# Expert stage of a decoder layer: first tiles at fixed places, one tile fewer, a turn's two layers alternating by unit

## Chip, cores and metric

One core of one Trainium2 chip. The metric is the device time of one execution in microseconds; the kernel before takes 400.27 us (median of 3 runs, 400.13 to 400.67). Its engines are named as in the profile: PE (matmul; PEld its weight loads), DVE (VectorE), ACT (ScalarE), POOL (GpSimd), SP (SyncE, which here only issues transfers). All data is float32, but for a few helpers.

## What is computed

4096 tokens of 128 numbers pass through windowed attention, cross attention with a top-6 mask, and then an expert layer, each followed by a residual sum and a normalisation. The part that matters here:

```python
aff = x @ centroids.T
eid = argmax(aff, axis=-1)                      # one of 8 experts for each token
alpha = sigmoid(sum(x * centroids[eid]))
xn = (x - mu) * rsqrt(var + EPS)
xln = xn * ln_g[eid] + ln_b[eid]
for e in range(8):
    h = relu(xln @ w1[e] + b1[e])               # 128 -> 512
    ffn = ffn + onehot[:, e:e+1] * (h @ w2[e] + b2[e])
out = layernorm(x + (x + alpha * ffn))
```

## The kernel before

The attention part handles the tokens in 16 pairs of tiles of 128 tokens, in a software pipeline of 7 stages (`turn`, 22 turns). Its last stage writes each token's row (128 numbers, gate, token number, mean, reciprocal deviation) to the DRAM tensor `slots`, by an indirect transfer of POOL, into the region of the token's expert (L481). Each region is filled from its start, and its last tile is padded with rows whose token number is out of range: SP and ACT load each expert's first free row into a register and store one tile of pad rows there (`pad_regions`, L296).

Then DVE makes the table (L896 to L931): how many tiles each expert fills, and for each of 40 tiles (`TILES` = 32 + 8, as many as there can be) its expert and its row in `slots`; tiles that no expert needs point to a tile of pad rows. Two words hold it: `row_code` for SP, one entry for a pair of tiles, and `round_code`, one entry for two turns with the experts of four pairs, three bits each.

The expert stage runs over 20 pairs of tiles (units u = 0 and 1, different experts in general), in a pipeline of 4 stages. `expert_turn(i)` is written once for each engine; in turn i it does, for both units, `scale` for pair i, `hidden` for pair i - 1, `result` for pair i - 2 and `store` for pair i - 3. `pipeline` (L278) writes 6 turns out, then loops over rounds of two turns (`Fori`, turns 6 to 19), and writes the last 3 out.

- SP (L375): loads pair i's two tiles into `g_in`, after POOL and DVE have read the pair two before.
- DVE (L935): `g_norm` (L942), `y_sb` = result plus bias (L952), `g_out` = final normalisation (L959), `zz` = residual sum (L967), its statistics (L971) and their aggregate (L979), `g_ln_t` = expert's scale and shift (L985); each step for unit 0, then for unit 1.
- PE (L1220): result matmuls with `w2` (L1233, 4 for a unit, two passes each), hidden matmuls with `w1` (L1243), transposes of `g_norm` (L1250).
- ACT (L667): the reciprocal deviation of the result (L673, L675), relu of the hidden layer (L686), a copy of the expert's `w1` (L664).
- POOL (L499): token numbers `g_tok` (L508), two indirect stores of the results (L514), copies of the input rows `g_two` and `g_cols` (L523, L524).

The engines wait for each other by semaphores. An expert's number comes from the round's word: `value_load` at the start of each round (L293), then shifts for each number (L294, `compute_val`). DVE, PE and ACT do this; POOL needs no expert. A wait for an operation of the same engine is written too, since the engine does not order its reads behind its writes: `zz` waits for `y_sb`, the statistics for `zz`, the aggregate for the statistics.

## Time and profile before

| | |
|---|---|
| time, median of 3 runs | 400.27 us |
| the profiled execution's own time | 400.47 us |
| its span, first to last instruction | 398.7 us |
| PE busy | 326.8 us (82%) |
| DVE busy | 314.7 us (79%) |
| ACT busy | 256.3 us (64%) |
| POOL busy | 155.8 us (39%) |
| first load of the expert stage issued | 286.87 us |
| last store issued | 390.16 us |

Times in the trace count from the span's start; the execution's own time is 1.8 us longer than its span. Busy shares are means over parts of different kind: attention fills the first 280 us, the expert stage the last 110. Within a stage it is the waits, and what ends them, that tell which engine sets the pace. A row whose idle time ends by "issue" waited for nothing that the profile shows: the engine's own register, branch and semaphore instructions ran.

### The profile page before, as it was taken

What the parts mean: (1) busy time and instruction counts of PE and PEld (TensorE: products, weight loads), DVE (VectorE), ACT (ScalarE), POOL (GpSimd) and SP (SyncE); (2) the same over time, 40 slices, a digit from 0 to 9 for tenths busy, and PEclk for the clock granted to TensorE, in tenths of its full rate; (3) what the DMA queues carried; (4) which work ended last, traced back from release to release, by engine and by line L of the source; (5) the groups of instructions that cost most, each with busy time, mean ns of one, the idle gap of its engine ahead of it and who ended that gap; (6) DMA issues with size and microseconds to landing.
All of it is one profiled execution on the core that took longest, in us unless ns stands there. A gap on an engine that the chain in (4) does not pass through costs nothing. (4 is left out here: it accounts for less than half of the span.)

```text
span 398.7 us, 13210 instructions
## 1 busy us (share of the span) xinstructions
PE 326.8 (82%) x3364; PEld 243.3 (61%) x3396; DVE 314.7 (79%) x1550; ACT 256.3 (64%) x747; POOL 155.8 (39%) x364
## 2 busy tenths in 40 slices
PE   4568999999999999999999987774099999899930
PEld 3435576676675665665675654452089888888820
DVE  0458799999999999999999988634558888888850
ACT  1435777677687677678678766431139888888830
POOL 5611221441441441451351342121234777667661
PEclk9988999999999999999999999865569999999985
DMA  3121111111233233133133101000211212121100
GB/s 102 52 55 40 29 47 43 46 52 40 53 105 94 57 102 99 50 102 104 47 102 82 42 23 28 8 15 14 81 44 44 60 53 59 48 58 55 40 20 0
DMA packets 36272, 21.90 MB, mean 55 GB/s; under 512 B 5177, under 2 KB 34169, under 8 KB 36234
## 3 DMA queue, kind: packets, MB, share of 16 engines
q1 hardware_dynamic: 33316, 16.91, 16.4%
q0 software_dynamic: 2304, 4.27, 3.2%
q8 instruction: 16, 0.26, 0.3%
q10 hardware_dynamic: 614, 0.28, 0.2%
q14 instruction: 22, 0.18, 0.2%
HBM read 12.37 MB, written 5.39 MB: 45 GB/s over the span
## 5 line engine op out<-in xcount | busy, mean ns | idle before, releaser
L728 DVE MAX8 top<-bank_s 128x8 f32<-128x64 f32 x512 | 69.8, 211 | 7.9 <-PE bank_s L1010 7.9
L553 ACT ACTIVATE p_t<-bank_s 128x1024 f32<-128x1024 f32 x32 | 32.8, 1024 | 37.7 <-PE bank_s L1046 37.7
L686 ACT ACTIVATE h_t<-bank_s,par_t 128x128 f32<-128x128 f32 x160 | 43.6, 381 | 18.6 <-PE bank_s L1243 18.6
L481 POOL DMA_INDIRECT slots<-rows,slot x32 | 31.7, 990 | 56.2 <-DVE slot L870 51.3
L514 POOL DMA_INDIRECT out<-g_out,g_tok x40 | 39.9, 998 | 21.3 <-POOL g_tok L508 10.3
L459 POOL CAST parts<-top 128x16 bf16<-128x16 f32 x32 | 6.5, 202 | 105.3 <-DVE top L728 105.3
L1243 PE MATMUL bank_s<-g_ln_t,w_own 128*128 128x128 f32 x320 | 41.5, 285 | 0.6 <-DVE g_ln_t L985 0.5
L1243 PEld LDWEIGHTS bank_s<-g_ln_t,w_own 128*128 128x128 f32 x320 | 38.9, 199 | 2.5 <-issue 1.6
L734 DVE TENSOR_TENSOR out_of<-bank_s,top 128x1024 bf16<-128x1024 f32 x32 | 39.0, 1217 | 0.4
L1010 PE MATMUL bank_s<-k_diag,qx_t 64*64 64x512 f32 x256 | 36.4, 640 | 3.1 <-DMA k_diag<-kx_t 3.1
L1046 PEld LDWEIGHTS bank_s<-ident,prob 128*128 128x128 f32 x256 | 28.3, 144 | 16.0 <-ACT prob L559 15.6
L559 ACT ACTIVATE prob<-bank_s 128x1024 f32<-128x1024 f32 x32 | 32.6, 1019 | 5.9 <-PE bank_s L1037 5.5
L1046 PE MATMUL bank_s<-ident,prob 128*128 128x128 f32 x256 | 35.5, 283 | 0.3
L1233 PE MATMUL bank_v<-w_sb,h_t 128*128 x160 | 23.7, 293 | 5.4 <-ACT h_t L686 5.4
L664 ACT ACTIVATE w_own<-w_sb 128x512 f32 x40 | 23.8, 673 | 6.4 <-DVE round_code L930 6.4
L942 DVE TENSOR_SCALAR g_norm<-g_in 128x128 f32<-128x128 f32 x40 | 17.4, 511 | 11.2 <-issue 6.8
L1233 PEld LDWEIGHTS bank_v<-w_sb,h_t 128*128 128x128 f32 x160 | 20.5, 197 | 8.6 <-issue 8.5
L1175 PE MATMUL bank_s<-x_t,wqkv_sb 128*128 128x256 f32 x64 | 19.0, 421 | 5.2 <-ACT x_t L624 2.7
L1095 PE MATMUL bank_s<-p_t,v_diag 128*32 128x64 f32 x1024 | 18.4, 226 | 5.3 <-ACT p_t L553 5.2
L1095 PEld LDWEIGHTS bank_s<-p_t,v_diag 128*32 128x32 f32 x1024 | 16.2, 114 | 8.8 <-issue 8.8
L1233 PE MATMUL bank_c<-w_sb,h_t 128*128 x160 | 21.6, 278 | 0.0
L523 POOL TENSOR_TENSOR g_two<-g_in 128x128 f32<-128x128 f32 x40 | 16.3, 407 | 12.6 <-DMA g_in<-slots 6.8
(189 smaller groups left out, 789.4 us busy)
## 6 DMA issues: line engine op xcount, KB each, us to landing
k_diag<-kx_t SPq DMA_DIRECT2D x128, 32.0 KB, 2.0
w_sb<-in_L_ffn_w SPq DMA_DIRECT2D x16, 256.0 KB, 2.7
g_in<-slots SPq DMA_DIRECT2D x40, 66.0 KB, 1.8
x_in<-in_x SPq DMA_DIRECT2D x16, 128.0 KB, 2.8
c_in<-in_ctx SPq DMA_DIRECT2D x16, 128.0 KB, 2.1
out<-g_out,g_tok POOLq DMA_INDIRECT x40, 2.2
slots<-rows,slot POOLq DMA_INDIRECT x32, 2.3
b_sb<-in_L_ffn_b SPq DMA_DIRECT2D x8, 64.0 KB, 3.5
```

The costliest lines, as they stand in the source:

```text
L481: pool.indirect_dma_start(out=slots[:], out_offset=bass.IndirectOffsetOnAxis(ap=slot[:, u:u + 1], axis=0), in_=rows[:, u, :], in_offset=No ...
L514: pool.indirect_dma_start(out=out, out_offset=bass.IndirectOffsetOnAxis(ap=g_tok[:, 1 - odd, u:u + 1], axis=0), in_=g_out[:, 1 - odd, u, : ...
L553: act.activation(p_t[:, u].rearrange("p j q -> p (j q)"), bank_s[:, 2 * u:2 * u + 2, :].rearrange("p b n -> p (b n)"), ACT.Copy).then_inc( ...
L559: act.activation(prob[:, u].rearrange("p h k -> p (h k)"), bank_s[:, 2 * u:2 * u + 2, :].rearrange("p b n -> p (b n)"), ACT.Exp, scale=flo ...
L686: act.activation(h_t[:, u, P * k:P * k + P], bank_s[:, u, P * k:P * k + P], ACT.Relu, bias=b1_t[:, bass.ds(own[u] * FC + k, 1)]).then_inc( ...
L728: last = dve.max(top8[:, u, h, :], bank_s[:, 2 * u + h // (HEADS // 2), SEQ * (h % (HEADS // 2)):SEQ * (h % (HEADS // 2)) + SEQ])
L734: dve.tensor_tensor(out_of[:, u], of_unit(u), top8[:, u, :, TOP - 1:TOP].to_broadcast([P, HEADS, SEQ]), ALU.is_lt).then_inc(out_done[u], 1)
L1010: last = nc.tensor.matmul(bank_s[SEQ * q:SEQ * q + SEQ, 2 * u + c, :], qx_t[half, 1 - odd, P * u + SEQ * q:P * u + SEQ * q + SEQ], k_diag[ ...
L1046: last = nc.tensor.transpose(bank_s[:, 2 * u + j // 4, P * (j % 4):P * (j % 4) + P], flat[:, P * j:P * j + P], ident[:])
L1095: last = nc.tensor.matmul(bank_s[32 * t:32 * t + 32, 2, at:at + SEQ], v_diag[:, odd, 2 * u + q, 4 * b + t, :], p_t[:, u, 4 * b + t, SEQ * ...
L1233: last = nc.tensor.matmul((bank_v, bank_c)[u][:, 0:D], h_t[:, u, P * k:P * k + P], w2_sb[:, bass.ds(own[u], 1), D * k:D * k + D].rearrange ...
L1243: last = nc.tensor.matmul(bank_s[:, u, P * k:P * k + P], w1_own[:, u, P * k:P * k + P], g_ln_t[:, u, :], start=True, stop=True)
```

## The change

- **First tiles fixed.** Pairs 0 to 3 are now the first tiles of the eight experts (pair n: experts 2n and 2n + 1), whose rows and experts are constants. Their loads wait for the scatters, not for the table. So that each region has a whole first tile, SP stores pad rows over all eight first tiles in the fifth attention turn (before the scatters, which wait for them), and the pads at the regions' ends go to row 128 of the region or later. The table lists only the other 32 tiles (`EXTRAS`). All eight end pads are issued by ACT, behind the copies of the first pair's `w1`; SP waits for them ahead of pair 4.
- **No tile forty.** Unit 1 of pair 19 is left out from the hidden layer on (`units`): 32 extra tiles would need 4096 tokens in whole tiles beyond the first ones, so the last can't be used.
- **Turn staggered.** PE alternates by unit: hidden of unit 0, result of unit 0, transposes, hidden of unit 1, result of unit 1. ACT and DVE follow. On DVE unit 0's chain from `y_sb` to the aggregate runs in one piece in the turn; unit 1's `y_sb` and `zz` stand at the turn's end and its statistics in the next turn. ACT makes unit 0's deviation at the end of the turn of its result, unit 1's in the next.
- **Register words at first use.** The round's word is loaded where the first expert number of a turn is needed, and not at all in turns 0 to 3.
- **Twice buffered.** `h_t` (relu) and `g_ln_t` (turned rows) get a second buffer by turn, and the waits that the single ones needed go back by one pair.
- POOL takes the tokens behind the stores in the turns that load no more pairs.

### How it moves instructions

DVE, a loop turn that loads no word, before, from the first y_sb (`g_mv` are the aggregates):

```order
L952 TENSOR_TENSOR y_sb<-bank_v,b_sb 128x128
L952 ISA [waits y_ps1,zz_done1]
L952 TENSOR_TENSOR y_sb<-bank_c,b_sb 128x128
L262 ISA
L959 TENSOR_SCALAR g_out<-zz,g_mv,g_rstd 128x128 [waits grstd_done0,stored00]
L959 TENSOR_SCALAR g_out<-zz,g_mv,g_rstd 128x128 [waits grstd_done1,stored01]
L967 SCALAR_TENSOR_TENSOR zz<-y_sb,g_cols,g_two 128x128 [waits y_done0,res_done0,gout_done0]
L967 SCALAR_TENSOR_TENSOR zz<-y_sb,g_cols,g_two 128x128 [waits y_done1,res_done1,gout_done1]
L971 BN_STATS g_stats<-zz 128x6 [waits zz_done0,s_consts]
L971 BN_STATS g_stats<-zz 128x6 [waits zz_done1,s_consts]
L975 REGISTER_ALU x3
L979 BN_AGGR g_mv<-g_stats 128x2 [waits gbn_done0,s_consts]
```

The same place in the changed kernel, from the statistics of unit 1 of the pair before:

```order
L1003 BN_STATS g_stats<-zz 128x6 [waits zz_done1,s_consts]
L1005 BN_AGGR g_mv<-g_stats 128x2 [waits gbn_done1,s_consts]
L266 ISA
L1011 TENSOR_SCALAR g_out<-zz,g_mv,g_rstd 128x128 [waits grstd_done0,stored00]
L314 REGISTER_ALU x4
L991 ISA [waits y_ps0,zz_done0]
L991 TENSOR_TENSOR y_sb<-bank_v,b_sb 128x128
L997 SCALAR_TENSOR_TENSOR zz<-y_sb,g_cols,g_two 128x128 [waits y_done0,res_done0,gout_done0]
L1003 BN_STATS g_stats<-zz 128x6 [waits zz_done0,s_consts]
L1005 BN_AGGR g_mv<-g_stats 128x2 [waits gbn_done0,s_consts]
L1011 TENSOR_SCALAR g_out<-zz,g_mv,g_rstd 128x128 [waits grstd_done1,stored01]
L314 REGISTER_ALU x3
```

What was interleaved by unit now follows itself: each of the three operations behind y_sb waits for the one ahead of it, and two groups of register instructions (L314, the experts' numbers) stand between operations.

DVE at the start of the loop's round, before:

```order
L284 ISA
L293 TENSOR_LOAD round_code
L293 ISA x2
L262 REGISTER_ALU
L941 ISA [waits gt_ps0]
L942 TENSOR_SCALAR g_norm<-g_in 128x128 [waits g_arrived00]
```

and the place of the load in the changed kernel:

```order
L1011 TENSOR_SCALAR g_out<-zz,g_mv,g_rstd 128x128 [waits grstd_done0,stored10]
L305 ISA
L305 TENSOR_LOAD round_code
L305 ISA x2
L314 REGISTER_ALU x4
L990 REGISTER_ALU [waits zz_done0]
L991 ISA [waits y_ps0]
L991 TENSOR_TENSOR y_sb<-bank_v,b_sb 128x128
```

The load moved from ahead of g_norm to between g_out and y_sb of unit 0.

POOL in the last three turns of the changed kernel (before, a g_tok stood ahead of each of the first two pairs of stores, and the last pair had two):

```order
L553 DMA out<-g_out,g_tok 4096x128 [waits gout_done0,tok_done,s_consts]
L553 DMA out<-g_out,g_tok 4096x128 [waits gout_done1,tok_done,s_consts]
L544 CAST g_tok<-g_cols 128x2 [waits res_done0,stored01,res_done1,stored00,s_consts]
L553 DMA out<-g_out,g_tok 4096x128 [waits gout_done0,tok_done,s_consts]
L553 DMA out<-g_out,g_tok 4096x128 [waits gout_done1,tok_done,s_consts]
L544 CAST g_tok<-g_cols 128x2 [waits res_done0,stored11,res_done1,stored10,s_consts]
L553 DMA out<-g_out,g_tok 4096x128 [waits gout_done0,tok_done,s_consts]
```

The tokens of a pair, which wait for earlier stores to land, moved behind the stores of the pair before. POOL's loop turns are unchanged.

### The diff, cut to its core

```diff
+EXTRAS = TILES - EXPERTS
+FIRST = EXPERTS // 2
+FIRST_ROUNDS = FIRST // 2
-        g_ln_t = sb("g_ln_t", [P, 2, P])
+        g_ln_t = sb("g_ln_t", [P, 2, 2, P])
-        h_t = sb("h_t", [P, 2, F])
+        h_t = sb("h_t", [P, 2, 2, F])
...
         def round_experts(eng, r):
 
-            code = eng.value_load(round_code[0:1, bass.ds(r, 1)], min_val=0, max_val=2 ** (8 * E_BITS) - 1)
-            return lambda odd, stage, u: (code >> (E_BITS * (2 * (stage + 1 - odd) + u))) & (EXPERTS - 1)
+            if isinstance(r, int) and r < FIRST_ROUNDS:
+                return lambda odd, stage, u: 2 * (2 * r + odd - stage) + u
+            held = []
+
+            def expert(odd, stage, u):
+                if not held:
+                    if nth(r, FIRST_ROUNDS):
+                        eng.wait_ge(table_done, 2)
+                    held.append(eng.value_load(round_code[0:1, bass.ds(r, 1)], min_val=0, max_val=2 ** (8 * E_BITS) - 1))
+                return (held[0] >> (E_BITS * (2 * (stage + 1 - odd) + u))) & (EXPERTS - 1)
+
+            return expert
+
+        def held_by(eng, experts):
+
+            for e in experts:
+                if not isinstance(e, int):
+                    eng.compute_val(e)
+            return experts
...
+        def units(n):
+
+            return range(1) if nth(n, EPAIRS - 1) else range(2)
...
-                    sp.dma_start(slots[EXPERTS * REGION:EXPERTS * REGION + P, :], pad_rows[:]).then_inc(padded, 16)
+                    for e in range(EXPERTS + 1):
+                        sp.dma_start(slots[e * REGION:e * REGION + P, :], pad_rows[:]).then_inc(padded, 16)
...
-            pad_regions(sp, range(0, EXPERTS // 2))
+            def load_first(n, odd):
+                if n == 0:
+                    sp.wait_ge(padded, 16 * (EXPERTS + 1))
+                    sp.wait_ge(scattered, 16 * 2 * PAIRS)
+                for u in range(2):
+                    after(sp, norm_done[u], n - 1)
+                    after(sp, res_done[u], n - 1)
+                    at = (2 * n + u) * REGION
+                    sp.dma_start(g_in[:, odd, u, :], slots[at:at + P, :]).then_inc(g_arrived[odd][u], 16)
+            for n in range(FIRST):
+                load_first(n, n % 2)
...
-                    sp.wait_ge(padded, 16 * (EXPERTS + 1))
-                    sp.wait_ge(scattered, 16 * 2 * PAIRS)
+                    sp.wait_ge(padded, 16 * (2 * EXPERTS + 1))
...
             def expert_turn(i, on, odd, expert):
+                def take_tokens():
...
+                if result and scale:
+                    take_tokens()
                 if store:
-                    for u in range(2):
+                    for u in units(d):
...
+                if result and not scale:
+                    take_tokens()
...
-            pad_regions(act, range(EXPERTS // 2, EXPERTS))
-            act.wait_ge(table_done, 2)
             act.wait_ge(expert_in, EXPERT_IN)
             def own_weights(n, u, expert):
...
             def expert_turn(i, on, odd, expert):
                 scale, hidden, result, store = on
-                a, b, d = i, i - 1, i - 3
-                if store:
-                    for u in range(2):
-                        act.wait_ge(gmv_done[u], d + 1)
-                        act.activation(g_lnv[:, u:u + 1], g_mv[:, u, 1:2], ACT.Ln, bias=EPS).then_inc(glnv_done[u], 1)
-                        act.wait_ge(glnv_done[u], d + 1)
-                        act.activation(g_rstd[:, u:u + 1], g_lnv[:, u:u + 1], ACT.Exp, scale=-0.5).then_inc(grstd_done[u], 1)
+                a, b, c, d = i, i - 1, i - 2, i - 3
+                def result_deviation(u, pair):
+                    act.wait_ge(gmv_done[u], pair + 1)
+                    act.activation(g_lnv[:, u:u + 1], g_mv[:, u, 1:2], ACT.Ln, bias=EPS).then_inc(glnv_done[u], 1)
+                    act.wait_ge(glnv_done[u], pair + 1)
+                    act.activation(g_rstd[:, u:u + 1], g_lnv[:, u:u + 1], ACT.Exp, scale=-0.5).then_inc(grstd_done[u], 1)
                 if hidden:
-                    own = [expert(odd, 1, u) for u in range(2)]
-                    for e in own:
-                        act.compute_val(e)
+                    own = held_by(act, [expert(odd, 1, u) for u in range(2)])
                 for u in range(2):
-                    if hidden:
-                        after_alone(act, (y_ps[u], b),
+                    if hidden and u in units(b):
+                        after_alone(act, (y_ps[u], b - 1),
                                          (h_ps[u], b + 1))
                         for k in range(FC):
-                            act.activation(h_t[:, u, P * k:P * k + P], bank_s[:, u, P * k:P * k + P], ACT.Relu,
+                            act.activation(h_t[:, 1 - odd, u, P * k:P * k + P], bank_s[:, u, P * k:P * k + P], ACT.Relu,
                                            bias=b1_t[:, bass.ds(own[u] * FC + k, 1)]).then_inc(ht_done[u], 1)
-                if scale:
-                    for u in range(2):
+                    if scale and not nth(a, 0):
                         own_weights(a, u, expert(odd, 0, u))
+                    if u == 0 and store and 1 in units(d):
+                        result_deviation(1, d)
+                if result:
+                    result_deviation(0, c)
+            for u in range(2):
+                own_weights(0, u, u)
+            pad_regions(act, range(EXPERTS))
...
+                def ended(u):
+                    after(dve, zz_done[u], c)
+                    dve.wait_ge(y_ps[u], c + 1)
+                    dve.tensor_tensor(y_sb[:, u, :], (bank_v, bank_c)[u][:, 0:D],
+                                      b2_sb[:, bass.ds(own[u], 1), :].rearrange("p e f -> p (e f)"),
+                                      ALU.add).then_inc(y_done[u], 1)
+                    after(dve, gout_done[u], c)
+                    dve.wait_ge(res_done[u], c + 1)
+                    dve.wait_ge(y_done[u], c + 1)
+                    dve.scalar_tensor_tensor(out=zz[:, u, :], in0=y_sb[:, u, :], scalar=g_cols[:, odd, u, GATE - D:GATE - D + 1],
+                                             in1=g_two[:, odd, u, :], op0=ALU.mult, op1=ALU.add).then_inc(zz_done[u], 1)
+                def result_statistics(u, pair):
+                    after_alone(dve, (zz_done[u], pair + 1))
+                    dve.bn_stats(g_stats[:, u, :], zz[:, u, :]).then_inc(gbn_done[u], 1)
+                    after_alone(dve, (gbn_done[u], pair + 1))
+                    dve.bn_aggr(g_mv[:, u, :], g_stats[:, u, :]).then_inc(gmv_done[u], 1)
+                def normalised(u):
+                    after(dve, stored[1 - odd][u], 16 * (d >> 1))
+                    dve.wait_ge(grstd_done[u], d + 1)
+                    dve.tensor_scalar(g_out[:, 1 - odd, u, :], zz[:, u, :], g_mv[:, u, 0:1], g_rstd[:, u:u + 1],
+                                      ALU.subtract, ALU.mult).then_inc(gout_done[u], 1)
                 if scale:
                     for u in range(2):
                         after(dve, gt_ps[u], a)
                         dve.wait_ge(g_arrived[odd][u], 16 * ((a >> 1) + 1))
                         dve.tensor_scalar(g_norm[:, u, :], g_in[:, odd, u, 0:D], g_in[:, odd, u, MEAN:MEAN + 1],
                                           g_in[:, odd, u, RSTD:RSTD + 1], ALU.subtract, ALU.mult).then_inc(norm_done[u], 1)
+                if store:
+                    if 1 in units(d):
+                        result_statistics(1, d)
+                    normalised(0)
                 if result:
...
+                    own = held_by(dve, [expert(odd, 2, u) for u in range(2)])
+                    ended(0)
+                    result_statistics(0, c)
+                if store and 1 in units(d):
+                    normalised(1)
                 if scale:
-                    normed = [expert(odd, 0, u) for u in range(2)]
-                    for e in normed:
-                        dve.compute_val(e)
-                if result:
-                    for u in range(2):
-                        after_alone(dve, (gbn_done[u], c + 1))
-                        dve.bn_aggr(g_mv[:, u, :], g_stats[:, u, :]).then_inc(gmv_done[u], 1)
-                if scale:
-                    for u in range(2):
-                        after(dve, h_ps[u], a)
+                    normed = held_by(dve, [expert(odd, 0, u) for u in range(2)])
+                    for u in range(2):
+                        after(dve, h_ps[u], a - 1)
                         dve.wait_ge(gt_ps[u], a + 1)
-                        dve.tensor_scalar(g_ln_t[:, u, :], bank_s[:, 2 + u, 0:P], g_t[:, bass.ds(normed[u], 1)],
+                        dve.tensor_scalar(g_ln_t[:, odd, u, :], bank_s[:, 2 + u, 0:P], g_t[:, bass.ds(normed[u], 1)],
                                           b_t[:, bass.ds(normed[u], 1)], ALU.mult, ALU.add).then_inc(gt_done[u], 1)
+                if result and 1 in units(c):
+                    ended(1)
...
                for u in range(2):
...
-                    if hidden:
+                    if hidden and u in units(b):
                         after(pe, ht_done[u], FC * b)
                         pe.wait_ge(gt_done[u], b + 1)
                         pe.wait_ge(w1_done[u], b + 1)
                         for k in range(FC):
                             last = nc.tensor.matmul(bank_s[:, u, P * k:P * k + P], w1_own[:, u, P * k:P * k + P],
-                                                    g_ln_t[:, u, :], start=True, stop=True)
+                                                    g_ln_t[:, 1 - odd, u, :], start=True, stop=True)
                         last.then_inc(h_ps[u], 1)
...
+                    if result and u == 0:
+                        own = held_by(pe, [expert(odd, 2, v) for v in range(2)])
+                    if result and u in units(c):
+                        after(pe, y_done[u], c)
+                        for k in range(FC):
+                            pe.wait_ge(ht_done[u], FC * c + k + 1)
+                            last = nc.tensor.matmul((bank_v, bank_c)[u][:, 0:D], h_t[:, odd, u, P * k:P * k + P],
+                                                    w2_sb[:, bass.ds(own[u], 1), D * k:D * k + D].rearrange("p e d -> p (e d)"),
+                                                    start=(k == 0), stop=(k == FC - 1))
+                        last.then_inc(y_ps[u], 1)
+                    if scale and u == 0:
+                        for v in range(2):
+                            after(pe, gt_done[v], a)
+                            pe.wait_ge(norm_done[v], a + 1)
+                            nc.tensor.transpose(bank_s[:, 2 + v, 0:P], g_norm[:, v, :], ident[:]).then_inc(gt_ps[v], 1)
```

Where a step only has another place now, the lines taken out are left out; they stand in the functions above.

## Rows read from the trace of the kernel before

**Rows 1.** order of time of POOL: start us, us, instruction, [idle before <-releaser].

```profile
303.21 1.01 POOL L514 DMA_INDIRECT out<-g_out,g_tok  x1 [3.97 <-DVE g_out L959]
...
349.59 1.01 POOL L514 DMA_INDIRECT out<-g_out,g_tok  x1 [0.67 <-POOL g_tok L508]
...
381.86 1.01 POOL L514 DMA_INDIRECT out<-g_out,g_tok  x1 [0.67 <-POOL g_tok L508]
```

**Rows 2.** order of time of DVE: turns 3, 14, 19 and 21.

```profile
300.45 0.35 DVE L942 TENSOR_SCALAR g_norm<-g_in 128x128 f32<-128x128 f32 x1 [0.29 <-issue]
...
351.16 1.23 DVE L942 TENSOR_SCALAR g_norm<-g_in 128x128 f32<-128x128 f32 x2 [0.82 <-issue]
...
373.76 0.59 DVE L942 TENSOR_SCALAR g_norm<-g_in 128x128 f32<-128x128 f32 x2
...
377.29 0.73 DVE L985 TENSOR_SCALAR g_ln_t<-bank_s,par_t 128x128 f32<-128x128 f32 x2
...
382.72 0.29 DVE L952 TENSOR_TENSOR y_sb<-bank_v,b_sb 128x128 f32<-128x128 f32 x1 [0.96 <-issue]
```

**Rows 3.** groups by line, 300 to 372: count | busy us, mean ns.

```profile
L942 DVE TENSOR_SCALAR g_norm<-g_in 128x128 f32<-128x128 f32 x32 | 14.7, 548 | 7.0 <-issue 6.5 <-DMA g_in<-slots 0.6
L959 DVE TENSOR_SCALAR g_out<-zz,g_mv,g_rstd 128x128 f32<-128x128 f32 x32 | 12.6, 432 | 0.3 <-ACT g_rstd L675 0.3
...
L967 DVE SCALAR_TENSOR_TENSOR zz<-y_sb,g_cols,g_two 128x128 f32<-128x128 f32 x32 | 9.6, 339 | 0.0
L971 DVE BATCH_NORM_STATS2 g_stats<-zz 128x6 f32<-128x128 f32 x30 | 7.1, 275 | 0.0
L952 DVE TENSOR_TENSOR y_sb<-bank_v,b_sb 128x128 f32<-128x128 f32 x16 | 4.5, 282 | 0.2 <-issue 0.2
...
L979 DVE BATCH_NORM_AGGREGATE g_mv<-g_stats 128x2 f32<-128x6 f32 x30 | 4.2, 182 | 0.9
```

**Rows 4.** order of time of DVE, a dependent pair in the last attention turns.

```profile
272.98 0.42 DVE L848 TENSOR_TENSOR z<-bank_b,x_kept 128x256 f32<-128x256 f32 x1 [2.54 <-PE bank_b L1167]
273.51 0.49 DVE L703 BATCH_NORM_STATS2 stats<-z 128x6 f32<-128x128 f32 x2
```

**Rows 5.** the chain of waits near the end: start us, us, what.

```profile
377.74 0.31 DVEq L293
378.08 0.19 DVEq L293
```

**Rows 6.** order of time of all engines, the step into the expert stage.

```profile
281.26 3.73 ACTq L301 DMA_DIRECT2D slots<-pad_rows  x4
...
282.31 0.96 POOL L481 DMA_INDIRECT slots<-rows,slot  x1 [0.30 <-issue]
...
286.87 0.93 SPq L388 DMA_DIRECT2D g_in<-slots  x2
```

**Rows 7.** order of time of POOL, the last store.

```profile
390.16 0.97 POOL L514 DMA_INDIRECT out<-g_out,g_tok  x1 [0.30 <-issue]
```

**Rows 8.** the page, DMA issues: count, KB each, us from issue to landing.

```profile
out<-g_out,g_tok POOLq DMA_INDIRECT x40, 2.2
slots<-rows,slot POOLq DMA_INDIRECT x32, 2.3
```

**Rows 9.** busy us and counts by engine, then PE's granted clock, DMA share, GB/s.

```profile
256.00:266.00 10.00, 5.43 (x51) 3.87 (x53) 5.88 (x31) 4.49 (x10) 2.81 (x6) 0.80 0.05 15
340.00:350.00 10.00, 9.19 (x76) 8.52 (x76) 8.71 (x32) 8.30 (x31) 6.99 (x15) 1.00 0.20 52
```

**Rows 10.** order of time of PE, sixteen hidden matmuls early and later.

```profile
290.66 3.76 PE L1243 MATMUL bank_s<-g_ln_t,w_own 128*128 128x128 f32 x16 [0.46 <-DVE g_ln_t L985]
...
297.10 1.95 PE L1243 MATMUL bank_s<-g_ln_t,w_own 128*128 128x128 f32 x16
```

**Rows 11.** order of time of SP's queue in the fifth attention turn.

```profile
51.25 0.58 SPq L362 DMA_DIRECT2D slots<-pad_rows  x1
...
60.15 5.06 SPq L349 DMA_DIRECT2D k_diag<-kx_t  x8
```

More of the change, by code:

```diff
@@ L388, in load_rows @@
                     sp.dma_start(g_in[:, odd, u, :], slots[bass.ds(rows_at[u], P), :]).then_inc(g_arrived[odd][u], 16)
-            for n in range(4):
-                load_rows(n, n % 2, n == 0)
-            with sp.Fori(2, EPAIRS // 2) as r:
+            for n in range(FIRST, FIRST + 2):
+                load_rows(n, n % 2, n == FIRST)
+            with sp.Fori(FIRST // 2 + 1, EPAIRS // 2) as r:
                 for odd in range(2):
@@ L473, in turn @@
                     pool.wait_ge(s_half, 3)
+                if nth(i, STAGES - 1):
+                    pool.wait_ge(padded, 16 * (EXPERTS + 1))
                 if on[6]:
@@ L955, in expert_turn @@
-                if store:
-                    for u in range(2):
-                        after(dve, stored[1 - odd][u], 16 * (d >> 1))
-                        dve.wait_ge(grstd_done[u], d + 1)
-                        dve.tensor_scalar(g_out[:, 1 - odd, u, :], zz[:, u, :], g_mv[:, u, 0:1], g_rstd[:, u:u + 1],
-                                          ALU.subtract, ALU.mult).then_inc(gout_done[u], 1)
-                if result:
-                    for u in range(2):
-                        after(dve, gout_done[u], c)
-                        dve.wait_ge(res_done[u], c + 1)
-                        dve.wait_ge(y_done[u], c + 1)
-                        dve.scalar_tensor_tensor(out=zz[:, u, :], in0=y_sb[:, u, :], scalar=g_cols[:, odd, u, GATE - D:GATE - D + 1],
-                                                 in1=g_two[:, odd, u, :], op0=ALU.mult, op1=ALU.add).then_inc(zz_done[u], 1)
-                    for u in range(2):
-                        after_alone(dve, (zz_done[u], c + 1))
-                        dve.bn_stats(g_stats[:, u, :], zz[:, u, :]).then_inc(gbn_done[u], 1)
@@ L1222, in expert_turn @@
                 a, b, c = i, i - 1, i - 2
-                if result:
-                    own = [expert(odd, 2, u) for u in range(2)]
-                    for e in own:
-                        pe.compute_val(e)
                 for u in range(2):
-                    if result:
-                        after(pe, y_done[u], c)
-                        for k in range(FC):
-                            pe.wait_ge(ht_done[u], FC * c + k + 1)
-                            last = nc.tensor.matmul((bank_v, bank_c)[u][:, 0:D], h_t[:, u, P * k:P * k + P],
-                                                    w2_sb[:, bass.ds(own[u], 1), D * k:D * k + D].rearrange("p e d -> p (e d)"),
-                                                    start=(k == 0), stop=(k == FC - 1))
-                        last.then_inc(y_ps[u], 1)
-                for u in range(2):
-                    if hidden:
+                    if hidden and u in units(b):
                         after(pe, ht_done[u], FC * b)
```

52 lines of the change are left out of this document (20 added, 32 removed).

## The prediction

> **What bounds the kernel now.** I read the order of time of POOL and of DVE over the expert stage (from 286.87 us on), then the durations by line. Ahead of that stage only the pad rows and a table step change, so the question is the length of a turn of `expert_turn`, of which 23 run, and what stands ahead of the first and behind the last.
>
> POOL first. From its first store of results (303.21) to the first store of its 18th pair (381.86) are 17 turns in 78.65 us, 4.63 each [rows 1]. The reader is to see that POOL's idle stretch ahead of a turn's first store, 0.67, ends by POOL's own `g_tok`: it waits for no other engine, so 4.63 is its own floor. Then DVE: its g_norm of pair 3 starts at 300.45, that of pair 19 at 373.76, 16 turns in 73.31 us, 4.58 each [rows 2]. A turn that loads no register word runs from 373.76 to the end of the last g_ln_t, 378.02: 4.26. In a loop turn that loads one, g_norm has 0.82 of idle ahead of it that ends by "issue", DVE's own register work. Beside POOL's work g_norm and g_out are stretched: a pair of g_norm takes 0.59 at 373.76 and 1.23 at 351.16, and the means over the stage are 548 and 432 ns against 0.34 for one that nothing disturbs [rows 3], 0.6 a turn. So DVE alone would need about 3.7 and 4.5 us in turn and is slowed to POOL's pace. Both engines stand near 4.6 us, DVE with half a microsecond in hand; a change that lengthens DVE's turn by more makes DVE the bound.
>
> **DVE's turn.** The 14 operations of a steady turn stay the same. What moves is their order: before, each step was done for unit 0 and then for unit 1; now unit 0 goes through y_sb, zz, statistics and aggregate in one piece, and unit 1 through y_sb and zz at the turn's end and through its statistics behind the next turn's g_norm.
>
> What that costs is read from two kinds of neighbours. Independent ones overlap: one g_norm takes 0.35, a pair 0.59 [rows 2], so the second starts 0.1 before the first ends. Dependent ones don't: the statistics on `z` start at 273.51, and `z` ended at 273.40, 0.11 earlier [rows 4]. With the mean durations by line [rows 3] the new turn is: two g_norm 0.59; unit 1's statistics 0.28, gap 0.11, aggregate 0.18; g_out of unit 0 0.34; register words 0.20; y_sb 0.28, gap 0.11; zz 0.34, gap 0.11; statistics 0.28, gap 0.11; aggregate 0.18; g_out of unit 1 0.34; register words 0.20; two g_ln_t 0.73; y_sb 0.28, gap 0.11; zz 0.34. Sum 5.11; at three places independent neighbours still overlap by 0.1: **4.8 us**.
>
> The register words have no row of their own before, as they stood beside the two g_norm. Bounds: nothing, and 0.46, which is the 0.96 ahead of the y_sb at 382.72, where load, words and wait stand bare [rows 2], less 0.31 and 0.19 for the load [rows 5]. I take 0.20 at each place, since the operation ahead (0.34) covers about half.
>
> A turn that loads the word did it at the round's start; now the load stands at its first use, behind g_out of unit 0, with y_sb waiting behind it. There 0.96 takes the place of 0.20, plus 0.76, and the loop's branch stays at the round's start: 0.32, the 0.82 less the load's 0.50. A round of two turns becomes 4.8 + 4.8 + 0.76 + 0.32 = 10.7, 5.3 a turn. Moving the load gains DVE nothing: it stood bare before and stands bare now.
>
> The same 16 turns, g_norm of pair 3 to that of pair 19: turn 3 has fixed experts and no words, 4.4; turns 4 and 5 load each, 5.56 each; turns 6 to 18 are 13 times 4.8 and seven times 1.08, 70.0. Sum 85.5 against 73.31: **+12.2**. The stretch beside POOL: at least 0, at most what it is now, 0.6 a turn, 9.6 in all. A slower turn leaves POOL more idle and g_out away from its copies, so I take 0.15 a turn, nearer to the lower end: **+2.4**.
>
> **The start.** The first loads waited for the table and their address words and went out at 286.87. Now they wait for the last scatter alone, issued at 282.31 [rows 6] and landed 2.3 later [rows 8], about 284.7. I take 284.9, 2.0 earlier. DVE's table is then nearly done; six tiny memsets in place of one lengthen it by some 0.3 and nobody waits for it. ACT's eight pad stores at 0.93 each (four in 3.73) [rows 6] end near 288, before its first relu can run. Some 0.5 is given back in turn 2, whose end now holds unit 1's y_sb and zz: **-1.5**, bounds -2.0 and 0.
>
> **The end.** From g_norm of pair 19 (373.76) to the last landing, issued at 390.16 [rows 7] and 2.2 later on its place [rows 8], it was 18.6. Now: the rest of turn 19 4.8; turn 20 without g_norm and g_ln_t 4.2; turn 21 to g_out of unit 1 3.4; then on POOL a store, g_tok and the start of the last store 2.1; landing 2.2: 16.7. A store fewer and the tokens taken behind the stores are in it. With 0.4 for waits on ACT: **-1.5**.
>
> **Covered.** PE and ACT keep their matmuls and activations (39 of 40 tiles); with DVE's turn at 5.3 they wait for it. Closest is y_sb of unit 0, which waits for eight hidden and eight result matmuls behind g_ln_t: by 1.95 for sixteen [rows 10] some 2.6 us with the handovers, where DVE takes 2.9 from its g_ln_t to that y_sb. The second buffers of `h_t` and `g_ln_t` free PE and ACT from waits that no longer decide; if DVE were faster than I think, PE's words ahead of the result matmuls would be late next. SP's eight more pad stores at 0.58 end near 56.5, the two loads of the turn behind them near 57.6, and its next work waits for data until 60.15 [rows 11]: nothing, and if that cover were gone, 4.7 once.
>
> Sum against the profiled execution's 400.47 (the median of the runs is 0.2 below it): 12.2 + 2.4 - 1.5 - 1.5 = +11.6, **412 us**.
>
> **A rule against this sum.** By the rows a dependent neighbour starts 0.21 later than an independent one. The Trainium skill, VectorE: DVE Perf Modes, section "The DRAIN you can't avoid", says that the next operation can't issue before the pipe is empty in any case, and that a semaphore between chained operations costs nothing extra. By that page the reordering would be free, which is the first rival below; the overlap of the pair in the rows speaks against it.
>
> **The rivals.**
> 1. Dependent neighbours cost no more and the words stay covered: DVE's turn stays below 4.6, and POOL's floor decides, as it does from any DVE turn of 4.6 downwards. Price: the start -2.0; 17 POOL turns at 4.60 instead of 4.63, -0.4; the end -2.6 (one store fewer, 1.3, and the stores no longer queued behind a wait for earlier landings, as much again): 395.5 us, faster. For it: POOL's stream in a steady turn is the old one. Against: the 0.11 and the 0.96.
> 2. Half of my exposed gaps are hidden: a turn near 4.8 with its loads, whose +3 over 16 turns the start and the end just pay back: 400.5 us, no change.
> 3. PE, then idle for a quarter of each turn, falls from 2.4 to 1.2 GHz. From 256 to 266, the last turns of attention with their pauses, its mean granted clock was 0.80, in the steady stretch of the expert stage 1.00 [rows 9]. At the lower level sixteen hidden matmuls took 3.76 instead of 1.95 [rows 10], which makes a PE turn near 7.8: 16 turns by 2.4 more, 450 us. Against: the pauses of the new turn are short, and PE has work in each part of it.
> That the change doesn't do what it says has no room: the order stands in the program.
>
> **Chances.** My forecast, DVE as the bound at 4.9 to 5.8 a turn: 0.77. Rival 1: 0.15. Rival 2: 0.05. Rival 3: 0.03. About 0.2% (0.8 us) is what this measurement can tell from no change. Faster by more: 0.15; within: 0.05; slower by more: 0.80. The forecast's own range is 404 (words covered, 15 turns by 0.4, and no stretch) to 420 (the stretch at its bound, or the words at theirs). To leave out no more than two in ten it reaches down to rival 2: 400 to 420.
>
> **What would show it.** Right: rounds 10.3 to 11.6 apart on DVE in the steady stretch (now 9.2); about 0.9 idle ahead of unit 0's y_sb in every second turn; statistics 0.11 behind zz; POOL's stores waiting for DVE's g_out where they waited for `g_tok`; the first load near 284.9. Wrong: POOL still without a wait for another engine and stores 4.6 apart (rival 1); DVE idle until PE's result, with a granted clock of 0.5 in the stage (rival 3).

## The result

The changed kernel takes 416.51 us (median of 4 runs, 416.14 to 417.33). Its ratio to the kernel before is 1.041 (95% interval 1.039 to 1.043): slower by 16 us, where 412 was forecast in a range of 400 to 420. Its profiled execution took 416.33 us, with a span of 414.2 us, 15.5 more than before. A few executions that stand far above the others of their kernel (1643 us in spread, 1025 in pe_back, 620 and 405 in the kernel before) are left out of the ratios below.

First, where the 15.5 arose. DVE in order of time (start us, us, instruction, idle before and what ended it): g_norm of pairs 0, 3 and 19.

```profile
286.76 1.01 DVE L1018 TENSOR_SCALAR g_norm<-g_in 128x128 f32<-128x128 f32 x2 [1.10 <-DMA g_in<-slots]
...
297.10 0.70 DVE L1018 TENSOR_SCALAR g_norm<-g_in 128x128 f32<-128x128 f32 x2
...
389.95 0.69 DVE L1018 TENSOR_SCALAR g_norm<-g_in 128x128 f32<-128x128 f32 x2
```

Pair 0 starts 2.0 earlier than before (288.73 then), pair 3 3.4 earlier (300.45 then, [rows 2]). From pair 3 to pair 19 it is 92.85 us for 16 turns, 5.80 each, where it was 73.31. The last store, 405.67, comes 15.7 behind pair 19, where it was 16.4 [rows 2, 7]. Sum: -3.4, +19.5, -0.7.

POOL's last store and SP's first load, in order of time, against 390.16 [rows 7] and 286.87 [rows 6]:

```profile
405.67 0.97 POOL L553 DMA_INDIRECT out<-g_out,g_tok  x1 [0.84 <-issue]
...
284.54 5.31 SPq L404 DMA_DIRECT2D g_in<-slots  x8
```

Next, a round of two loop turns on DVE, the first of which loads the word:

```profile
336.43 1.04 DVE L1018 TENSOR_SCALAR g_norm<-g_in 128x128 f32<-128x128 f32 x2
...
339.24 0.29 DVE L991 TENSOR_TENSOR y_sb<-bank_v,b_sb 128x128 f32<-128x128 f32 x1 [0.90 <-issue]
339.67 0.35 DVE L997 SCALAR_TENSOR_TENSOR zz<-y_sb,g_cols,g_two 128x128 f32<-128x128 f32 x1
340.12 0.29 DVE L1003 BATCH_NORM_STATS2 g_stats<-zz 128x6 f32<-128x128 f32 x1
340.52 0.18 DVE L1005 BATCH_NORM_AGGREGATE g_mv<-g_stats 128x2 f32<-128x6 f32 x1
340.63 0.35 DVE L1011 TENSOR_SCALAR g_out<-zz,g_mv,g_rstd 128x128 f32<-128x128 f32 x1
...
342.68 0.70 DVE L1018 TENSOR_SCALAR g_norm<-g_in 128x128 f32<-128x128 f32 x2
...
347.37 0.61 DVE L997 SCALAR_TENSOR_TENSOR zz<-y_sb,g_cols,g_two 128x128 f32<-128x128 f32 x1
348.03 1.06 DVE L1018 TENSOR_SCALAR g_norm<-g_in 128x128 f32<-128x128 f32 x2
```

The reader is to see three things. A round is 11.60 (336.43 to 348.03). In unit 0's chain each operation starts 0.10 to 0.14 behind the end of the one it needs (340.12 against 339.67 + 0.35, 339.67 against 339.24 + 0.29), while g_out, which needs none of them, starts 0.07 before the aggregate ends (340.63 against 340.52 + 0.18). And g_norm and the zz ahead of it are long: 1.04 for a pair that takes 0.6 undisturbed, 0.61 for a zz that takes 0.35.

POOL's waits from 301 to 390 (waiting instruction, what it waited for: us in total, times, longest):

```profile
POOL out L553 <- DVE g_out L1011: 24.5, 19, 1.7
POOL out L553 <- POOL g_tok L544: 5.3, 8, 0.7
```

Where the stores waited for POOL's own g_tok [rows 1], they now wait for DVE's g_out. PE's granted clock (the number behind the five busy times and counts) stays at 1.00, the upper of its two levels (2.4 GHz), in this stretch, as in [rows 9]:

```profile
340.00:350.00 10.00, 6.83 (x57) 6.51 (x58) 8.29 (x27) 6.77 (x25) 5.71 (x14) 1.00 0.14 41
```

### The profile page after: what moved, and what is told of

The parts are those of the page before. It is cut to its first block and busy times, and to the rows that moved or that the text cites. A ratio compares the mean times of both kernels' runs of the same rounds, so it can differ in the third digit from the quotient of the medians.

```text
span 414.2 us, 12968 instructions
## 1 busy us (share of the span) xinstructions
PE 328.5 (79%) x3379; PEld 244.1 (59%) x3380; DVE 321.6 (78%) x1551; ACT 257.5 (62%) x741; POOL 153.6 (37%) x363
## 5 line engine op out<-in xcount | busy, mean ns | idle before, releaser
L724 ACT ACTIVATE h_t<-bank_s,par_t 128x128 f32<-128x128 f32 x156 | 44.8, 369 | 39.7 <-PE bank_s L1281 38.2
L1281 PE MATMUL bank_s<-g_ln_t,w_own 128*128 128x128 f32 x312 | 44.9, 289 | 22.0 <-issue 21.8
L1281 PEld LDWEIGHTS bank_s<-g_ln_t,w_own 128*128 128x128 f32 x312 | 39.9, 200 | 25.2 <-issue 24.8
L553 POOL DMA_INDIRECT out<-g_out,g_tok x39 | 38.6, 990 | 39.5 <-DVE g_out L1011 30.2
L1099 PEld LDWEIGHTS bank_s<-ident,prob 128*128 128x128 f32 x256 | 28.3, 144 | 15.4 <-ACT prob L600 15.0
L1290 PE MATMUL bank_v<-w_sb,h_t 128*128 (+1 forms) x160 | 23.3, 290 | 3.5 <-issue 3.3
L703 ACT ACTIVATE w_own<-w_sb 128x512 f32 (+1 forms) x40 | 25.6, 644 | 0.0
L1228 PE MATMUL bank_s<-x_t,wqkv_sb 128*128 128x256 f32 x64 | 19.9, 438 | 5.2 <-ACT x_t L665 2.5
L564 POOL TENSOR_TENSOR g_two<-g_in 128x128 f32<-128x128 f32 x40 | 16.2, 405 | 11.7 <-DVE zz L997 6.4
L997 DVE SCALAR_TENSOR_TENSOR zz<-y_sb,g_cols,g_two 128x128 f32<-128x128 f32 x39 | 16.2, 416 | 5.2 <-DVE y_sb L991 0.2
L1290 PE MATMUL bank_c<-w_sb,h_t 128*128 (+1 forms) x152 | 20.1, 275 | 0.0
```

Of the source, the lines that this page charges most:

```text
L553: pool.indirect_dma_start(out=out, out_offset=bass.IndirectOffsetOnAxis(ap=g_tok[:, 1 - odd, u:u + 1], axis=0), in_=g_out[:, 1 - odd, u, : ...
L724: act.activation(h_t[:, 1 - odd, u, P * k:P * k + P], bank_s[:, u, P * k:P * k + P], ACT.Relu, bias=b1_t[:, bass.ds(own[u] * FC + k, 1)]). ...
L1099: last = nc.tensor.transpose(bank_s[:, 2 * u + j // 4, P * (j % 4):P * (j % 4) + P], flat[:, P * j:P * j + P], ident[:])
L1281: last = nc.tensor.matmul(bank_s[:, u, P * k:P * k + P], w1_own[:, u, P * k:P * k + P], g_ln_t[:, 1 - odd, u, :], start=True, stop=True)
L1290: last = nc.tensor.matmul((bank_v, bank_c)[u][:, 0:D], h_t[:, odd, u, P * k:P * k + P], w2_sb[:, bass.ds(own[u], 1), D * k:D * k + D].rear ...
```

## The experiments

"16 turns" is always g_norm of pair 3 to g_norm of pair 19 in the profiled execution: 73.3 before, 92.9 changed. Ratios are to the kernel before on the same chip.

**1. The order put back (order_back).** On DVE, PE and ACT:

```diff
-    result_statistics(1, d); normalised(0); ended(0); result_statistics(0, c); normalised(1); ...; ended(1)
+    y_sb 0, 1; g_out 0, 1; zz 0, 1; statistics 0, 1; aggregate 0, 1; g_ln_t 0, 1
```

> The changed kernel with the turn's order on DVE, PE and ACT put back as it was before (step by step for both units); first tiles, tile forty, words at first use and second buffers stay. Theory (the dependent neighbours on DVE made its turn longer than POOL's): POOL's 4.63 us a turn decides again, 16 turns in some 74 us, and the gains of start and end stay: 396.5 us, between 395 and 398.5. Rival (the words, the first tiles or the buffers cost the time): it stays above 410.

395.12 us, ratio 0.988 (0.986 to 0.991); 16 turns 74.2, 4.64 each. The staggered order costs all of the loss and more; what is left of the change gains 1.2%. POOL waits for its own g_tok again (what g_tok waits for is shown in experiment 7):

```profile
POOL out L553 <- POOL g_tok L544: 7.2, 12, 0.7
```

**2. Words at the round's start as well (back_words_start).** The load goes back into round_experts, ahead of the turn.

> As order_back, and the round's word is loaded at the start of each round again: what is left of the change is first tiles, tile forty, POOL's tail and the second buffers. Theory: the word's load stands bare on DVE in either place and DVE has half a microsecond in hand: same as order_back within 1 us, 396.5. Rival (loading at first use gains by itself): 2 us or more slower than order_back.

394.89 us, ratio 0.989 (0.986 to 0.993): no difference. Under POOL's pace the place of the load doesn't matter.

**3. Only the words back (words_start).** The same edit on the changed kernel, staggered order kept.

> The changed kernel with its staggered order, and only the words loaded at the start of each round again. Theory: DVE pays the load (about 0.7 us a round) in either place: 416.5 us, within 1.5. Rival (a load in the middle of the chain, between g_out and y_sb, is what costs): 0.7 a round over 9 rounds, 410 us.

411.61 us, ratio 1.030 (1.027 to 1.033): 4 to 5 us less. The rival's number came true, and the step "moving the load gains DVE nothing" of the prediction fell. What the load's place changes is seen on DVE and POOL, in order of time:

```profile
336.59 0.60 DVE L1012 TENSOR_SCALAR g_norm<-g_in 128x128 f32<-128x128 f32 x2 [0.78 <-issue]
...
347.79 0.60 DVE L1012 TENSOR_SCALAR g_norm<-g_in 128x128 f32<-128x128 f32 x2 [0.76 <-issue]
...
335.90 0.42 POOL L558 TENSOR_TENSOR g_two<-g_in 128x128 f32<-128x128 f32 x1
...
336.39 0.40 POOL L558 TENSOR_TENSOR g_two<-g_in 128x128 f32<-128x128 f32 x1
```

The rival's reason did not come true: the load's pause is about as long as before (0.78 for 0.90). But it now lies beside most of POOL's copies (335.90 to 336.98), and g_norm behind it takes 0.60 instead of 1.04. A round is 11.20. New theory: the load itself costs the same in either place; at the round's start it keeps g_norm away from POOL's copies.

**4. POOL's copies thinned (thin_after), and with the words at the start (thin_words_start).**

```diff
-    pool.tensor_tensor(g_two[:, odd, u, :], g_in[:, odd, u, 0:D], g_in[:, odd, u, 0:D], ALU.add)
+    pool.tensor_tensor(g_two[:, odd, u, 0:8], g_in[:, odd, u, 0:8], g_in[:, odd, u, 0:8], ALU.add)
```

These kernels leave out the residual of 120 of the 128 columns, which stay zero.

> The changed kernel, with POOL's doubling of the input rows (g_two) cut to 8 of 128 columns; the rest of g_two holds zeros from the start. Theory (POOL's copies stretch DVE's g_norm and zz beside them by about 0.45 us a turn in the changed kernel): a round falls from 11.6 to 10.7, 8 to 9 rounds, 409 us, and g_norm comes as a pair of 0.6 in every turn. Rival (DVE's operations last long for another reason, and POOL is off the path): within 1.5 us of 416.5.

410.52 us, ratio 1.024 (1.021 to 1.027): 6 us less, a little under the theory. 16 turns 87.25 instead of 92.85, a round 10.97:

```profile
336.68 0.60 DVE L1019 TENSOR_SCALAR g_norm<-g_in 128x128 f32<-128x128 f32 x2 [0.30 <-issue]
...
347.65 0.60 DVE L1019 TENSOR_SCALAR g_norm<-g_in 128x128 f32<-128x128 f32 x2 [0.30 <-issue]
```

g_norm is short in all but two turns, and the 0.30 of the loop's branch, which a stretched zz hid, stands bare. Not all of the stretch is gone. From 334 on, in every second turn, g_out of unit 1 takes 0.59 or 0.60 instead of 0.35, beside POOL's first store and with no copy near it:

```profile
345.42 0.60 DVE L1012 TENSOR_SCALAR g_out<-zz,g_mv,g_rstd 128x128 f32<-128x128 f32 x1
...
344.97 1.01 POOL L554 DMA_INDIRECT out<-g_out,g_tok  x1 [0.67 <-POOL g_tok L545]
```

> thin_after (the changed kernel with POOL's g_two cut to 8 of 128 columns, the rest zeros) with the words loaded at the start of each round. Theory (words_start gained its 5 us only because the load's pause at the round's start lets POOL's copies pass before g_norm, so that g_norm isn't stretched): with hardly any copies there is nothing to gain, 410.5 us, within 1.5. Rival (a load in the middle of the turn costs in itself, by what waits behind it): 406.5 or less.

408.45 us, ratio 1.019 (1.017 to 1.021): between theory and rival by its time, 2.1 under thin_after. The two profiled executions (409.70 and 412.35) tell where most of it lies: g_norm of pair 0 started at 286.86 here and at 288.92 in thin_after, while the 16 turns took 87.21 against 87.25. The difference stands ahead of the stage, in attention, where the two kernels are the same, and three of thin_after's six executions took 409.3 to 409.7 too. In the turns the load's place is worth nothing once the copies are thin, against 3.25 (92.85 to 89.60) with full copies. Why attention ended 2 us apart stays open.

**5. Independent operations between dependent ones (spread).**

```diff
-    g_norm, g_norm, stat 1, aggr 1, g_out 0, y_sb 0, zz 0, stat 0, aggr 0, g_out 1, g_ln_t, g_ln_t, y_sb 1, zz 1
+    g_norm, stat 1, g_norm, aggr 1, g_out 0, y_sb 0, g_out 1, zz 0, g_ln_t, stat 0, g_ln_t, y_sb 1, aggr 0, zz 1
```

> The changed kernel, with DVE's operations of a turn put in another order: one independent operation stands between any two that depend on each other (g_norm, statistics 1, g_norm, aggregate 1, g_out 0, y_sb 0, g_out 1, zz 0, g_ln_t, statistics 0, g_ln_t, y_sb 1, aggregate 0, zz 1). Same operations, same semaphores, PE, ACT and POOL as changed. Theory (a dependent neighbour starts about 0.2 us later than an independent one, at five places of a turn): 1.0 us a turn less, rounds of 9.6 instead of 11.6, some 401 us, between 398 and 406. Rival (DVE's wait is for PE's result or ACT's deviation, and the gaps only fill it): within 3 us of 416.5.

405.83 us, ratio 1.014 (1.012 to 1.016), 16 turns 84.16: 0.54 a turn less where 1.0 was expected. The group of g_out (count | busy, mean ns | idle before and its releaser) has the rest:

```profile
L1012 DVE TENSOR_SCALAR g_out<-zz,g_mv,g_rstd 128x128 f32<-128x128 f32 x32 | 11.9, 371 | 8.0 <-ACT g_rstd L715 8.0
```

8.0 us over 16 turns, 0.50 a turn, now wait for ACT's deviation of unit 1, a wait that the changed kernel doesn't have there: 0.54 + 0.50 = 1.04. With that wait counted in, the gaps at five places cost what was said, and about half of it went into the wait behind them. No run took the gaps off without the wait.

**6. One engine's order back at a time (pe_back, dve_back).**

```diff
-    hidden 0, result 0, transposes, hidden 1, result 1      (pe_back: PE alone)
+    result 0, result 1, hidden 0, hidden 1, transposes
```

> The changed kernel with PE's order alone put back (results of both units, hidden of both, transposes); DVE and ACT stay staggered. Theory (DVE's own turn is the bound, PE's order is off the path): 416.5 us, within 2. Rival (PE's alternation delays the results that y_sb of unit 0 waits for): 412 or less.

430.84 us, ratio 1.074 (1.070 to 1.078): neither, and 14 us worse. PE's waits from 301 to 400, and DVE's group of g_out there:

```profile
PE bank_c L1281 <- DVE y_sb L991: 24.0, 15, 1.9
```

```profile
L1011 DVE TENSOR_SCALAR g_out<-zz,g_mv,g_rstd 128x128 f32<-128x128 f32 x30 | 10.3, 344 | 12.9 <-ACT g_rstd L715 12.4
```

PE's result of unit 1 stands early in its turn and waits each time (1.6 on the mean) for y_sb of unit 1, which frees the bank at DVE's turn's end. "PE's order is off the path" held for the changed order only.

> The changed kernel with DVE's order alone put back (each step for both units); PE alternates by unit, ACT as changed. Theory (the two orders only fit each other: y_sb of unit 1 stands early on DVE, and PE gives that result last in its turn): a ring of DVE's y_sb to g_ln_t (3.2) and PE's turn behind it (4.2), some 7 us a turn, 440 us. Rival (the staggered chains on DVE alone made the change slow): 400 us or less.

469.31 us, ratio 1.171 (1.166 to 1.176): the ring, and worse than estimated. DVE from 301 to 430:

```profile
L997 DVE TENSOR_TENSOR y_sb<-bank_v,b_sb 128x128 f32<-128x128 f32 x15 | 4.4, 292 | 33.4 <-PE bank_v L1278 33.4
L997 DVE TENSOR_TENSOR y_sb<-bank_c,b_sb 128x128 f32<-128x128 f32 x15 | 4.4, 292 | 33.8 <-PE bank_c L1278 33.8
```

Both y_sb wait 2.2 a turn for PE's results, and PE, now waiting too, lost its clock in places (0.66 on the mean here):

```profile
340.00:350.00 10.00, 6.97 (x34) 6.81 (x34) 4.20 (x14) 4.02 (x14) 3.20 (x8) 0.66 0.09 24
```

**7. POOL's pace in the kernel before (thin_before).** The edit of thin_after.

> The kernel before, with the same cut. Theory (POOL's own chain of 4.63 us a turn sets the pace): POOL's turn falls by about 0.6, DVE at some 3.7 and 4.5 and PE at 4.2 come next, a round falls from 9.25 to about 8.5, 394 us. Rival (POOL only follows DVE): 400 us, or down by no more than 1.

399.77 us, ratio 0.998 (0.996 to 1.000). The rival by its number, but not by its reason: POOL's turn stayed at 4.61 (343.83 to 348.44), as in the kernel before.

```profile
343.83 1.01 POOL L515 DMA_INDIRECT out<-g_out,g_tok  x1 [0.68 <-POOL g_tok L509]
345.15 0.97 POOL L515 DMA_INDIRECT out<-g_out,g_tok  x1 [0.30 <-issue]
346.12 0.22 POOL L524 TENSOR_TENSOR g_two<-g_in 128x8 f32<-128x8 f32 x1
...
347.58 0.19 POOL L509 CAST g_tok<-g_cols 128x2 uint32<-128x2 f32 x1 [0.58 <-POOL g_cols L525]
...
348.44 1.01 POOL L515 DMA_INDIRECT out<-g_out,g_tok  x1 [0.67 <-POOL g_tok L509]
```

From the first copy to g_tok it takes 1.46 with 8 columns and 1.47 with 128 (310.13 to 311.60 in the kernel before). The copies themselves got shorter, 0.89 instead of 1.05, but g_tok didn't wait for them, though the view names g_cols. It overwrites row numbers that the stores ahead of it read, and waits until these have landed: 345.15 + 2.2 (median from issue to landing in this run) is 347.35, and g_tok starts at 347.58. By the landing times in the traces it starts 0.20 behind that landing in every turn, in this run and in the kernel before. So POOL's turn of 4.6 is a ring: 1.32 to the second store, 2.43 from there to g_tok, 0.86 to the next store. The copies lie inside the 2.43, and thinning them can't shorten it. What opens the ring is another place for g_tok, in the next three runs.

**8. POOL's turn reordered (tokens_behind, copies_first, between_stores)**, all on back_words_start. POOL's order in a loop turn:

```diff
-    g_tok, store 0, store 1, copies          (back_words_start)
+    store 0, store 1, g_tok, copies          (tokens_behind)
+    g_tok, copies, store 0, store 1          (copies_first)
+    store 0, g_tok, copies, store 1          (between_stores)
```

> back_words_start (order of before, words at the round's start, first tiles and tile forty as changed) with POOL's g_tok behind the two stores in every turn, not only in the last ones. Theory (POOL's turn is its own chain, and g_tok with the 0.41 ahead of it and the 0.67 behind it stands bare in it): POOL's turn falls from 4.63 to about 4.3, and 17 turns give 4 to 6 us: 390 us. Rival (the pace is set elsewhere, or the same waits reappear behind the stores): 394.9, within 1.

392.19 us, ratio 0.979 (0.977 to 0.981); 16 turns 71.6 instead of 74.8. POOL's ring was the bound: behind the stores, g_tok waits only for those of the turn before, which have landed by then. It gives way by 0.2 a turn only, as the next bound stands close. A POOL row and, five microseconds on, a DVE row:

```profile
339.57 1.01 POOL L545 DMA_INDIRECT out<-g_out,g_tok  x1 [1.06 <-DVE g_out L991]
...
345.66 0.62 DVE L977 TENSOR_SCALAR g_norm<-g_in 128x128 f32<-128x128 f32 x2 [0.94 <-DMA g_in<-slots]
```

POOL now waits for DVE, and DVE for rows whose load had waited for POOL's copies.

> back_words_start with POOL's turn in another order: g_tok, the copies of the input rows, then the two stores. Theory (with tokens_behind POOL's own chain was no longer bare; then the ring g_out, two stores, g_tok, copies, load of g_in, g_norm of the pair two later, 8.9 us for two turns, decided): the copies free g_in 2.3 us earlier, and g_tok's 0.67 no longer stands ahead of a store; rounds of 8.4 to 8.8 us, 388 us, 3 to 5 below tokens_behind. Rival (POOL's chain of some 4.4 us still decides, or the stores now come too late): 391 or more.

407.67 us, ratio 1.017 (1.012 to 1.021): a miss by 20 us, for a wait that was overlooked.

```profile
341.01 0.97 POOL L555 DMA_INDIRECT out<-g_out,g_tok  x1 [0.30 <-issue]
...
343.44 0.19 POOL L538 CAST g_tok<-g_cols 128x2 uint32<-128x2 f32 x1 [1.46 <-issue]
```

g_tok overwrites the row numbers of the pair whose stores were issued just ahead of it, so it waits until they land: 341.01 + 2.3 (median landing of the stores in this run) is 343.3. In the order of before the copies fill a part of that wait; in tokens_behind and between_stores at least one store of the next pair lies between.

> back_words_start with POOL's turn in the order store of unit 0, g_tok, copies, store of unit 1. In copies_first g_tok waited for the stores issued just ahead of it to land (2.2 us); here a store of 1.0 and the pause of 0.3 lie between, so that wait is nearly covered, and the copies free g_in 1.3 us earlier than in tokens_behind. Theory (the ring by POOL's stores, copies and the load of g_in set tokens_behind's 8.9 a round): rounds of 8.6, 390 us. Rival (the wait for landings, or another engine, holds it): 392 or more.

391.29 us, ratio 0.976 (0.975 to 0.978), between theory and rival; 16 turns 71.1, and the later rounds 8.6 to 8.7 as expected. The fastest version of the study: the changed kernel's start and end, the order of before, POOL's copies between its stores, 2.4% under the kernel before. tokens_behind is close behind (0.977 to 0.981), on another chip.

## Why the prediction was right, and where it wasn't

**The bound changed over, as forecast.** POOL's stores wait for g_out, and the turn's length is DVE's. order_back shows the other side: with the old order POOL's 4.64 returns, and the time, 395.12, is close to the 395.5 that the first rival had for a change whose order costs nothing. POOL's floor was right in size and not in what makes it: "it waits for no other engine" left out that g_tok waits for the stores to land (experiment 7).

**Dependent neighbours: right.** 0.21 a place was taken from one pair in attention [rows 4]; the rows above show 0.10 to 0.14 of gap for dependent ones and 0.07 of overlap for the independent g_out, and spread found 1.04 a turn for five places, its new wait counted in. The Trainium skill, VectorE: DVE Perf Modes, section "The DRAIN you can't avoid", measured that a semaphore between chained operations costs nothing extra, and adds that a next operation that is not held starts before the pipe is empty. The overlap of g_out agrees with the second. The gaps of 0.10 to 0.14 do not agree with the first; the prediction, which left the second out, worked out a free reordering from that section, and by it the time would have been 395.5.

**The turn without stretch: right, as far as thin_after tells.** 85.5 for 16 turns; thin_after, with next to no copies beside DVE, took 87.25. Its turns 3 to 5 took 15.4 (15.5 in the sum), its steady rounds 10.97 (10.7), and the long g_out beside POOL's first store makes 0.25 of the 0.3. The first waits of y_sb at a load are ended there by PE's result (1.06 and 0.81), about as long as the load itself (0.90): PE stands as close behind DVE as "Covered" said.

**The stretch: mis-sized.** 2.4 was taken, 5.6 came (92.85 less 87.25), inside the stated bounds of 0 and 9.6. The reason for choosing low was that a slower turn gives POOL more idle time. But POOL isn't free to use it: its second store waits for g_out of unit 1 and so comes to lie beside zz of unit 1 in each turn, and its copies, which follow the store, beside the next g_norm:

```profile
347.08 0.98 POOL L553 DMA_INDIRECT out<-g_out,g_tok  x1 [0.92 <-DVE g_out L1011]
348.06 0.43 POOL L564 TENSOR_TENSOR g_two<-g_in 128x128 f32<-128x128 f32 x1
```

The zz of 347.37 ended at 347.98, before the first copy began, so what stretched it was not a copy running beside it. Over the 16 turns the lengths beyond 0.35 add up to 7.0 us: 4.2 in g_norm, 2.3 in zz, 0.4 in g_out. With thin copies zz is short again (in every second turn it then starts 0.11 behind the store instead of 0.3); that the copies stretched g_norm is shown, which part of POOL's store stretches zz and g_out isn't. The Trainium skill, SBUF — State Buffer, section "SBUF: two separate sides", says that DVE and GpSimd share a pair of ports as an exclusive lock, for DVE's operations in a 2-port mode, or with two inputs from SBUF where GpSimd's operation reads SBUF too. The rows agree in so far as zz and g_norm were stretched while y_sb, whose first input comes from a bank, kept its 0.28; who held which port no run here shows.

**The load's place: wrong.** "Moving the load gains DVE nothing: it stood bare before and stands bare now" was right of the load (0.90 and 0.78) and wrong of the turn: in the staggered order a load at the round's start keeps g_norm clear of most of the copies. It did not do so in the kernel before, where the g_norm behind the load took 1.23 [rows 2]. Cost: 3.25 of the 19.5, part of the stretch above.

**The start: -3.4 against -1.5.** The first load went out at 284.54 (forecast 284.9) and pair 0 began 2.0 earlier as said. The 0.5 to be given back wasn't: pair 0 to pair 3 took 10.3 instead of 11.7. order_back has 10.1, so it isn't the staggered order. The traces show PE's granted clock coming back sooner, first before, then changed:

```profile
286.00:296.00 10.00, 6.29 (x27) 5.74 (x28) 3.18 (x9) 3.67 (x11) 2.42 (x9) 0.50 0.24 57
```

```profile
286.00:296.00 10.00, 8.41 (x53) 7.74 (x53) 4.85 (x15) 5.29 (x17) 2.64 (x11) 0.71 0.34 75
290.67 2.82 PE L1281 MATMUL bank_s<-g_ln_t,w_own 128*128 128x128 f32 x16
```

Before, PE stood at the lower level (0.50, 1.2 GHz) up to 296, and sixteen hidden matmuls took 3.76 [rows 10]; now it was at the upper one from 292 to 296 (1.00, in order_back as well), and sixteen that ran across the rise took 2.82. DVE waits for PE in these turns. The prediction's sum has no term for it. No run changed the clock alone, so how much of the 1.4 us it gave stays open.

**The end: -0.7 against -1.5.** Turn 19 took 5.4 (4.8 in the sum; in part the stretch again), and POOL's store at 403.65 started 0.87 behind the end of the g_out that it waited for (402.43 + 0.35), a handover that the sum left out.

**The third rival**, PE's fall to 1.2 GHz, didn't come in the steady stretch of the changed kernel (1.00); dve_back has 0.66 from 340 to 350, where PE waits longer.

**The sum.** Forecast: 12.2 + 2.4 - 1.5 - 1.5. Measured: 13.9 (87.25 less 73.31), 5.6, -3.4, -0.7. The start's extra 1.9 came from something the prediction didn't have and hid about a third of what the other terms missed by; that part of the hit is luck.

## What to carry over

Take operations that depend on each other apart on an engine before asking which engine is busy: here the same operations took 4.64 or 5.80 us a turn by their order alone (and 4.64 was POOL's pace, not DVE's). An order on one engine fits the orders of the others or fails: with PE's or DVE's order alone put back the kernel was slower than with all or none. Where a pause is placed, look at what it keeps apart. And where an operation waits for several things, ask which came last: POOL's copies looked like a part of its turn and lay inside a wait for a landing.

## What the runs showed of the hardware

- POOL's indirect store of 128 rows landed 2.2 us behind its issue (median; 2.3 in copies_first), and the operation that overwrites its row numbers started 0.20 behind the landing (before, thin_before); the copies that lie in between cost nothing, long or short (thin_before).
- An operation of DVE was stretched beside POOL's work: a pair of g_norm from 0.60 to 1.04 beside the copies, a zz from 0.35 to 0.61 beside the second store (after), a g_out from 0.35 to 0.60 beside the first store (thin_after). y_sb kept its 0.28.
- On DVE an operation that waits for the one ahead of it started 0.10 to 0.14 behind its end, one that doesn't 0.07 ahead of it (after).
